# A graph network kernel: where messages are biased, selected and summed in its four recurrent steps

**Trace summary.** One profiled execution on the slowest core, in us unless ns is written; L12 is line 12 of the kernel. 1 busy time (PEld: TensorE's weight loads), 2 busy tenths in 40 slices (PEclk: granted clock), 3 DMA queues, 4 the chain that ended last, 5 costly groups with the idle time before them and its releaser, 6 DMA issues. The chain is left out here.

```text
span 6515.9 us, 70304 instructions
## 1 busy us (share of the span) xinstructions
PE 4228.4 (65%) x13088; PEld 2107.9 (32%) x13088; DVE 4370.6 (67%) x6372; ACT 2723.7 (42%) x4465; POOL 4292.8 (66%) x3977
## 2 busy tenths in 40 slices
PE   0028888377777777887888788879978880112321
PEld 0014444143444333443444344434434440001110
DVE  3868888387878786776777677768866664445432
ACT  0346666255555554444444444445533331111000
POOL 2878777733333326776777677677767767774777
PEclk9999999688888888999999899989989995555555
DMA  2876645244444433433344343345445552222331
GB/s 77 299 256 211 201 164 168 64 161 135 159 138 146 151 127 113 113 115 100 109 116 117 95 115 113 111 119 141 140 113 146 145 144 69 72 72 81 106 98 57
DMA packets 701758, 843.04 MB, mean 129 GB/s; under 512 B 183378, under 2 KB 339525, under 8 KB 701647
## 3 DMA queue, kind: packets, MB, share of 16 engines
q1 hardware_dynamic: 572286, 716.54, 33.9%
q0 software_dynamic: 129360, 125.36, 9.4%
HBM read 420.11 MB, written 425.30 MB: 130 GB/s over the span
## 5 line engine op out<-in xcount | busy, mean ns | idle before, releaser
L380 POOL DMA_INDIRECT step_g<-f_rows,lab_i x1568 | 1742.7, 1111 | 659.1 <-issue 476.8
L760 POOL DMA_INDIRECT nd_g<-h_and_label,src_i x392 | 419.7, 1071 | 699.1 <-DVE sgn_t L1056 592.2
L1345 DVE COPY_PREDICATED step_msg<-step_mask,step_p_w 128x512 f32<-128x512 uint8 x588 | 427.7, 727 | 530.6 <-ACT step_p_w L1290 499.6
L1247 PE MATMUL step_p_w<-step_gT,wT 128*128 128x512 f32 x1568 | 747.4, 599 | 3.4 <-ACT step_gT L1259 2.7
L736 POOL DMA_INDIRECT nd_xg<-in_x,dst_i x392 | 450.4, 1149 | 237.1 <-issue 119.1
L778 PE MATMUL nd_p_r<-nd_fT,wT 128*128 128x512 f32 x588 | 354.9, 688 | 279.9 <-DVE nd_fT L1027 263.3
L1899 POOL DMA_INDIRECT out<-attend_o,last_i x392 | 407.3, 1039 | 178.7 <-issue 119.2
L380 POOL DMA_INDIRECT logits_g<-h_rows,lab_i x392 | 413.1, 1054 | 153.1 <-issue 119.2
L380 POOL DMA_INDIRECT typed_g<-h_rows,lab_i x392 | 406.9, 1038 | 154.4 <-issue 119.2
L751 POOL DMA_INDIRECT h_and_label<-slot,lab_at x392 | 421.4, 1075 | 126.1 <-issue 123.4
L913 ACT ACTIVATE nd_cand<-nd_pre,bias 128x512 f32<-128x512 f32 x392 | 281.9, 719 | 423.7 <-DVE nd_pre L1012 423.7
(11 more groups left out here) (272 smaller groups left out, 9865.9 us busy)
## 6 DMA issues: line engine op xcount, KB each, us to landing
f_rows<-nd_ro SPq DMA_DIRECT2D x294, 256.0 KB
h_rows<-nd_cen SPq DMA_DIRECT2D x98, 512.0 KB
step_mask<-masks SPq DMA_DIRECT2D x392, 128.0 KB
step_fT<-f_turned SPq DMA_DIRECT2D x196, 256.0 KB
f_turned<-step_fn SPq DMA_DIRECT2D x147, 256.0 KB, 2.0
f_rows<-step_rows SPq DMA_DIRECT2D x147, 256.0 KB
h_and_label<-nd_hx SPq DMA_DIRECT2D x49, 528.0 KB
f_rows<-nd_h SPq DMA_DIRECT2D x49, 512.0 KB, 3.0
```

The source lines that it names most:

```text
L380: nc.gpsimd.indirect_dma_start(out=g[:, c % RING, j, :], out_offset=None, in_=table, in_offset=bass.IndirectOffsetOnAxis(ap=idx[:, 8 * c + ...
L760: nc.gpsimd.indirect_dma_start(out=g[:, c % 2, j, :], out_offset=None, in_=m.ht, in_offset=bass.IndirectOffsetOnAxis(ap=m.src_i[:, 8 * c + ...
L1247: pe.matmul(p_w[k % 2][:], lhsT=m.wT[:, WK + k, :], rhs=gT[:, h], start=True, stop=True).then_inc(s_w, 1)
L1345: nc.vector.copy_predicated(msg[:, h], mask[:, h, k], p_w[k % 2][:]).then_inc(s_sel, 1)
```

**Old kernel.**

| | before |
|---|---|
| median of 3 runs | 6526.3 us (6524.91 to 6544.19) |
| the profiled execution, its time and its span | 6518.16 us, 6515.9 us |
| busy over the whole span: TensorE, VectorE, ScalarE, GpSimd | 4228.4, 4370.6, 2723.7, 4292.8 us |
| first and last gather of the four steps start at | 2480.3 us, 4790.6 us |
| from 3100 to 3700 us (600 us): busy TensorE, VectorE, ScalarE, GpSimd | 502.9, 428.7, 280.9, 447.9 us |
| granted TensorE clock there, as a share of full | 0.96 |
| a pair of 128x512 gate matmuls as one row of the timeline | 1.02 us, pairs starting 0.86 us apart |

**Reference program.**

```python
def step(feat, _):
    transformed = jnp.einsum('nd,khd->knh', feat, W) + b[:, None, :]     # K = 4 edge types
    msgs = transformed[etypes, src]
    a = jax.ops.segment_sum(msgs, dst, num_segments=num_nodes)
    gi, gh = a @ w_ih.T + b_ih, feat @ w_hh.T + b_hh
    i_r, i_z, i_n = jnp.split(gi, 3, axis=-1)
    h_r, h_z, h_n = jnp.split(gh, 3, axis=-1)
    r, z = jax.nn.sigmoid(i_r + h_r), jax.nn.sigmoid(i_z + h_z)
    n = jnp.tanh(i_n + r * h_n)
    return (1.0 - z) * n + z * feat, None
feat, _ = jax.lax.scan(step, h, None, length=4)
```

**Modification.** The message of type 0 is biased in place in its own PSUM bank (two banks, by parity of the chunk). The products of types 1 to 3 go one after the other through one bank, and ScalarE writes them with their bias to SBUF (`wb`); VectorE selects them into the PSUM message, and its scans read the message from PSUM. Turned input rows and finished rows share the bank `p_t`. VectorE does the update of chunk j - 2 ahead of the scan of chunk j - 1, and the orders of TensorE and ScalarE are shifted to match.

```diff
--- before.py
+++ after.py
@@ -1114,21 +1114,21 @@
         g = sb("g", [P, RING, 8, D])
         gT = sb("gT", [P, 2, L])
         mask = sb("mask", [P, 2, 4, L], U8)
-        msg = sb("msg", [P, 2, L])
+        wb = sb("wb", [P, 3, L])
         aT = sb("aT", [P, 2, L])
         carry = sb("carry", [P, 1])
         fT = sb("fT", [P, 2, L])
         rg = sb("rg", [P, L])
         zg = sb("zg", [P, L])
+        cand = sb("cand", [P, L])
         pre = sb("pre", [P, L])
-        cand = sb("cand", [P, L])
         dif = sb("dif", [P, L])
         fn = sb("fn", [P, 2, L])
         rows = sb("rows", [P, 2, 8, D])
         p_t = ps("p_t")
-        p_w = [ps(f"p_w{k}") for k in range(2)]
+        p_m = [ps(f"p_m{h}") for h in range(2)]
+        p_w = ps("p_w")
         p_r, p_z, p_n, p_i = ps("p_r"), ps("p_z"), ps("p_n"), ps("p_i")
-        p_o = ps("p_o")
         if last:
             x1T = sb("x1T", [P, 2, L])
         s_init = sem("init")
@@ -1195,56 +1195,61 @@
         def _(pe):
             def body(j, q):
                 h = q % 2
+                f, agg = fT[:, 1 - h], aT[:, 1 - h]
                 if live(j, C):
                     pe.wait_ge(s_g[q], arrived(j, q, 8))
-                    if not is_below(j, 1):
-                        pe.wait_ge(s_gt, j)
+                    if not is_below(j, 3):
+                        pe.wait_ge(s_rows, j - 2)
                     settle(pe, s_tick)
                     turn(pe, p_t, g[:, q].rearrange("p j d -> p (j d)"), m.ident[:]).then_inc(s_t, 1)
                 if live(j - 1, C):
-                    f = fT[:, 1 - h]
                     pe.wait_ge(s_fl[1 - h], landed(j - 1, 1 - h, 1))
                     if not is_below(j - 1, 1):
                         pe.wait_ge(s_r, j - 1)
                         pe.wait_ge(s_pre, 2 * (j - 2) + 1)
-                        pe.wait_ge(s_z, j - 1)
                     pe.matmul(p_r[:], lhsT=m.wT[:, HR, :], rhs=f, start=True, stop=False)
                     pe.matmul(p_n[:], lhsT=m.wT[:, HN, :], rhs=f, start=True, stop=True)
+                if live(j, C):
+                    pe.wait_ge(s_gt, j + 1)
+                    if not is_below(j, 2):
+                        pe.wait_ge(s_scan, 4 * (j - 1))
+                    pe.matmul(p_m[h][:], lhsT=m.wT[:, WK, :], rhs=gT[:, h], start=True, stop=True).then_inc(s_w, 1)
+                    transform(j, h, 1)
+                if live(j - 1, C):
+                    if not is_below(j - 1, 1):
+                        pe.wait_ge(s_z, j - 1)
                     pe.matmul(p_z[:], lhsT=m.wT[:, HZ, :], rhs=f, start=True, stop=False)
-                if live(j, C):
-                    pe.wait_ge(s_gt, j + 1)
-                    for k in range(2):
-                        transform(j, h, k)
-                if live(j - 1, C):
-                    pe.wait_ge(s_scan, 4 * j)
-                    pe.matmul(p_r[:], lhsT=m.wT[:, IR, :], rhs=aT[:, 1 - h], start=False, stop=True).then_inc(s_gates, 1)
-                    if not is_below(j - 1, 1):
-                        pe.wait_ge(s_pre, 2 * (j - 1))
-                    pe.matmul(p_i[:], lhsT=m.wT[:, IN, :], rhs=aT[:, 1 - h], start=True, stop=True).then_inc(s_gates, 1)
-                    pe.matmul(p_z[:], lhsT=m.wT[:, IZ, :], rhs=aT[:, 1 - h], start=False, stop=True).then_inc(s_gates, 1)
-                if live(j, C):
-                    for k in range(2, 4):
-                        transform(j, h, k)
                 if live(j - 2, C):
                     pe.wait_ge(s_f, j - 1)
-                    if not is_below(j - 2, 1):
+                    if live(j, C):
+                        pe.wait_ge(s_gt, j + 1)
+                    elif is_last(j - 2, C):
                         pe.wait_ge(s_rows, j - 2)
                     settle(pe, s_tick)
                     if last:
                         for k in range(4):
-                            mm = pe.matmul(p_o[:, k * P:(k + 1) * P], lhsT=fn[:, h, k * P:(k + 1) * P], rhs=m.center[:], start=True, stop=True)
+                            mm = pe.matmul(p_t[:, k * P:(k + 1) * P], lhsT=fn[:, h, k * P:(k + 1) * P], rhs=m.center[:], start=True, stop=True)
                     else:
-                        mm = turn(pe, p_o, fn[:, h], m.ident[:])
+                        mm = turn(pe, p_t, fn[:, h], m.ident[:])
                     mm.then_inc(s_o, 1)
+                if live(j, C):
+                    transform(j, h, 2)
+                if live(j - 1, C):
+                    pe.wait_ge(s_scan, 4 * j)
+                    pe.matmul(p_r[:], lhsT=m.wT[:, IR, :], rhs=agg, start=False, stop=True).then_inc(s_gates, 1)
+                    if not is_below(j - 1, 1):
+                        pe.wait_ge(s_pre, 2 * (j - 1))
+                    pe.matmul(p_i[:], lhsT=m.wT[:, IN, :], rhs=agg, start=True, stop=True).then_inc(s_gates, 1)
+                    pe.matmul(p_z[:], lhsT=m.wT[:, IZ, :], rhs=agg, start=False, stop=True).then_inc(s_gates, 1)
+                if live(j, C):
+                    transform(j, h, 3)
 
             def transform(c, h, k):
-                if k == 2:
-                    pe.wait_ge(s_wb, 4 * c + 1)
-                elif k == 3:
-                    pe.wait_ge(s_sel, 3 * c + 1)
+                if k > 1:
+                    pe.wait_ge(s_wb, 4 * c + k)
                 elif not is_below(c, 1):
-                    pe.wait_ge(s_sel, 3 * (c - 1) + 2 + k)
-                pe.matmul(p_w[k % 2][:], lhsT=m.wT[:, WK + k, :], rhs=gT[:, h], start=True, stop=True).then_inc(s_w, 1)
+                    pe.wait_ge(s_wb, 4 * c)
+                pe.matmul(p_w[:], lhsT=m.wT[:, WK + k, :], rhs=gT[:, h], start=True, stop=True).then_inc(s_w, 1)
 
             staged(pe, C, 2, body)
 
@@ -1258,10 +1263,15 @@
                         act.wait_ge(s_w, 4 * (j - 1))
                     nc.scalar.copy(gT[:, h], p_t[:]).then_inc(s_gt, 1)
                     act.wait_ge(s_w, 4 * j + 1)
-                    if not is_below(j, 2):
-                        act.wait_ge(s_scan, 4 * (j - 1))
-                    nc.scalar.activation(msg[:, h], p_w[0][:], ACT.Identity, bias=m.bias[:, B_K:B_K + 1]).then_inc(s_wb, 1)
+                    nc.scalar.activation(p_m[h][:], p_m[h][:], ACT.Identity, bias=m.bias[:, B_K:B_K + 1]).then_inc(s_wb, 1)
                     with_bias(j, 1)
+                if live(j - 2, C):
+                    act.wait_ge(s_o, j - 1)
+                    if not is_below(j - 2, 2):
+                        act.wait_ge(s_rs[h], landed(j - 4, h, 1))
+                    nc.scalar.copy(rows[:, h].rearrange("p j d -> p (j d)"), p_t[:]).then_inc(s_rows, 1)
+                if live(j, C):
+                    with_bias(j, 2)
                 if live(j - 1, C):
                     act.wait_ge(s_gates, 3 * (j - 1) + 1)
                     if not is_below(j - 1, 1):
@@ -1271,23 +1281,18 @@
                     if not is_below(j - 1, 1):
                         act.wait_ge(s_dif, 2 * (j - 1))
                     nc.scalar.activation(zg[:], p_z[:], ACT.Sigmoid, bias=m.bias[:, B_Z:B_Z + 1]).then_inc(s_z, 1)
-                if live(j - 1, C):
                     act.wait_ge(s_pre, 2 * j)
                     if not is_below(j - 1, 1):
                         act.wait_ge(s_f, j - 1)
                     nc.scalar.activation(cand[:], pre[:], ACT.Tanh, bias=m.bias[:, B_IN:B_IN + 1]).then_inc(s_cand, 1)
                 if live(j, C):
-                    with_bias(j, 2)
                     with_bias(j, 3)
-                if live(j - 2, C):
-                    act.wait_ge(s_o, j - 1)
-                    if not is_below(j - 2, 2):
-                        act.wait_ge(s_rs[h], landed(j - 4, h, 1))
-                    nc.scalar.copy(rows[:, h].rearrange("p j d -> p (j d)"), p_o[:]).then_inc(s_rows, 1)
 
             def with_bias(c, k):
                 act.wait_ge(s_w, 4 * c + k + 1)
-                nc.scalar.activation(p_w[k % 2][:], p_w[k % 2][:], ACT.Identity, bias=m.bias[:, B_K + k:B_K + k + 1]).then_inc(s_wb, 1)
+                if not is_below(c, 1):
+                    act.wait_ge(s_sel, 3 * (c - 1) + k)
+                nc.scalar.activation(wb[:, k - 1], p_w[:], ACT.Identity, bias=m.bias[:, B_K + k:B_K + k + 1]).then_inc(s_wb, 1)
 
             staged(act, C, 2, body)
 
@@ -1297,13 +1302,13 @@
 
             def body(j, q):
                 h = q % 2
+                if live(j - 2, C):
+                    update(j - 2, h)
                 if live(j - 1, C):
                     dve.wait_ge(s_sel, 3 * j)
                     if not is_below(j - 1, 2):
                         dve.wait_ge(s_gates, 3 * (j - 2))
-                    scan_chunk(nc, dve, Chain(dve, s_scan, 4 * (j - 1)), j - 1, mask[:, 1 - h, 0], msg[:, 1 - h], aT[:, 1 - h], carry)
-                if live(j - 2, C):
-                    update(j - 2, h)
+                    scan_chunk(nc, dve, Chain(dve, s_scan, 4 * (j - 1)), j - 1, mask[:, 1 - h, 0], p_m[1 - h], aT[:, 1 - h], carry)
                 if live(j, C):
```

(24 more changed lines are left out.)

**Effect.** Faster: a run takes 0.75% less time than it did.

| | before | after |
|---|---|---|
| median | 6525.6 us (6523.09 to 6544.19, 4 runs) | 6482.01 us (6474.99 to 6484.71, 4 runs) |
| ratio to before | | 0.9925, 95% interval 0.9905 to 0.9945 |
| span of the profiled execution | 6515.9 us | 6473.2 us |
| busy TensorE, VectorE, ScalarE, GpSimd | 4228.4, 4370.6, 2723.7, 4292.8 us | 4200.3, 4319.1, 2751.9, 4219.7 us |

The kernel is 43.6 us faster. In the text, "before" and "after" are the kernels before and after the change. The first fence is from the page of after: the gathers, which before were busy 1742.7 us, and the selects.

What follows compares the result with a forecast made beforehand. GpSimd's gathers were taken as the bound, 11.32 us a chunk; 60 us less stretch, part given back through the dependence loop and single bank, left 35 us gain: 6526 - 35 = 6491 us, predicted as 6490, range 6425 to 6570.

Steps and rivals of the forecast that it cites:

- GpSimd paces the four steps: In the four steps GpSimd's gathers, not the edited engines, set the pace: 2219.5 us, 11.32 us for each of 196 chunks.
- The main cause: Gathers beside the scans: scans leave the class reading two SBUF tensors; stretch 0.6 instead of 0.9 us a chunk, 60 us less.
- The selects join the class that stretches gathers: On VectorE, three selects of about 0.73 us each now read two SBUF tensors; time in that class 4.6 to 4.3 us.
- Shorter pieces cost less: On GpSimd, a gather caught by a 0.7 us instruction loses less than one caught by a scan (1.28 us each).
- A loop of dependences comes near the gathers' pace: Across TensorE, ScalarE and VectorE, gate matmuls through scans and hand-overs take 10.9 us together, giving back part of the gain.
- TensorE's wait for ScalarE at the one bank for transforms: At the single transform bank, TensorE also waits for ScalarE; no separate size was given.
- The strongest way to the other side: Loop and single bank become the bound, 11.7 us a chunk instead of 11.3: 75 us more, 6600 us; chance of slower 0.28.

**Why the prediction was right, and where its sizes were off.**

The forecast was 6490 us; the kernel went from 6525.6 to 6482.0 us.

**GpSimd paces the four steps: right.** Its gathers follow each other with issue gaps alone in both kernels. In the first three steps a chunk takes 11.3 to 11.4 us before and 10.9 us after, and TensorE waits for the last gather of nearly every chunk.

**The main cause, shown: the change takes the two segment scans off a second SBUF read, and the gathers beside them stop stretching.** The sum of the gathers fell from 1742.7 to 1670.2 us, where the prediction had 60 us less. It expected 0.3 us in each of the 196 chunks; it was 0.49 us in the 147 chunks of the first three steps and 0.01 in the last step. With the message alone put back in SBUF, and all orders and banks as after the change, it rose to 1775.3 us and the kernel to 6571.7 us, 0.5% slower than before the change (0.35 to 0.68%). Beside scans that read PSUM a gather takes 1.00 us; before, those that overlapped both scans averaged 0.36 us above that. VectorE's scan itself takes the same 1.27 to 1.28 us either way.

**The selects join the class that stretches gathers: right, and they now hold most of what is left.** A gather can be put down to the VectorE instruction with two SBUF inputs that was running 0.18 us after its start (the last section has the count). By it the scans held 287 gathers before, 94.0 us beyond 1.00 us each, and the update 230, 82.7 us. After the change the selects hold 275, 85.3 us, and the update 71, 16.3 us. So 94.0 us went with the scans and 66.4 us with the update, and the selects gave 85.3 us back. The update loses its part because the last select now runs right ahead of it: a gather held by that select ends inside the update, and the next one starts near the update's end. With the message back in SBUF it is the same (18.9 us on the update). With the update moved ahead in the kernel before, where the selects read PSUM, the update still held 62.9 us. So its part fell mainly because the selects in front of it now read SBUF. No run has all the new orders with selects that read PSUM, so the net price of moving the selects is not measured.

**Shorter pieces cost less (a gather caught by a select loses less than one caught by a scan): right for the longest loss, hardly for the mean.** The longest gather fell from 1.98 to 1.51 us. But a gather that was held lost 0.33 us on average beside a scan and 0.31 beside a select. The sum fell mainly because fewer gathers were held, 346 and not 517.

**A loop of dependences comes near the gathers' pace: right as a mechanism, mis-sized in the last step.** Predicted was one loop of 10.9 us for all steps (gate matmuls, sigmoid, tanh, last biased copy, last select, update, scans), costing 25 of 60 us; the 25 was not worked out. In the first three steps it stays hidden at 10.9 us a chunk, and the order of VectorE's work keeps it there: with the update behind the scan in the changed kernel a chunk took 14.1 us and the kernel 7032 us. The term that was too small is the update of the last step. It has one more addition of 0.69 us in the loop, which the sum left out; the loop became 11.52 us against gathers every 11.14. That step pays 17.7 us more than before the change (599.4 against 581.7 us, drain included), all of it in the drain, and its gathers gained nothing: 427.3 us before, 426.7 after. Without that addition the step took 566.7 us and the kernel 6454.9 us. TensorE's wait for ScalarE at the one bank for transforms, which was also to cost something, came to 6.2 us in all four steps, on TensorE and not on the path of the gathers.

**The balance.** Gathers 72.5 us less, drains of the first three steps 12.7 us more, drain of the last step 18.4 us more: 41.4 us, against 35 predicted and 43.6 measured. Both gain and give-back were taken about a fifth too small, and that the difference came out close is luck. The drains of the first three steps grow with the new orders and not with where the message lies: with it back in SBUF they were 35.5, 34.8 and 33.6 us, before the change 30 to 31.

**The strongest way to the other side (loop and single bank take 11.7 us a chunk and become the bound, 6600 us): wrong for this kernel, real beside it.** In the last step the loop did take 11.52 us, but the ring of four took up the lag, and GpSimd never waited for a slot. The update moved ahead in the kernel before the change, and nothing else, costs 3.4%.

**What to carry to other kernels.**

Where GpSimd's indirect DMAs pace a stage, look at which VectorE instructions read two SBUF tensors: here moving one input of the longest of them to PSUM gained time although the scans themselves got no faster. What joins that class in exchange, and what runs right behind it, decides how much is left of the gain. Then sum the loop of dependences for every variant of the stage, the last with its extra instruction too, for the gain ends where that loop begins. A reordering is judged by that loop, and a sum made at full TensorE clock is too small once the loop makes TensorE wait.

**What the runs showed of the hardware.**

A gather lost time at one moment only. I took each gather's start plus 0.18 us and asked of the timeline whether a VectorE instruction with two SBUF tensor inputs was running then. For every gather longer than 1.06 us one was: 517 of 517 before the change, 346 of 346 after it, 581 of 581 with the message back in SBUF. The reverse holds less strictly: of the other gathers, 69 of 1051, 109 of 1222 and 108 of 987 had one as well. The timeline shows why for the kernel before: in 49 of the 69 that instruction had begun at most 0.27 us earlier, that is, at most 0.1 us ahead of the gather, and the other 20 came in its last 0.07 us, where little is left to lose. Every stretched gather of that kernel had one that had begun at least 0.28 us earlier. A stretched gather ends 0.81 us after that instruction's end where it is a scan, 0.86 where it is a select of the changed kernel, and 0.87 where it is of the update (medians, with nearly all between 0.8 and 0.9): in the kernel before, a scan from 3004.27 to 3005.55 us held a gather that started at 3004.56 until 3006.36. So the loss is what is left of the instruction at that moment, not a share of its length; at the most it was 0.98 us beside a scan and 0.51 beside a select.

The Trainium skill, page "SBUF — State Buffer", section "SBUF: two separate sides", says that VectorE and GpSimd share one pair of ports as an exclusive lock. A VectorE instruction with two SBUF inputs, against a GpSimd operation that reads SBUF, or that GpSimd operation holds it for its whole length, whichever starts first, and the other is blocked. The gathers read their row numbers (`lab_i`) from SBUF. By that rule a scan with one input in PSUM leaves the gathers alone, and the trace agrees: 1.00 us for a gather beside such a scan, against 1.80 us beside a scan of two SBUF tensors. It also agrees for the 49 gathers that began before the instruction or just behind its start and went free.

TensorE's granted clock was lower where the loop made it wait: from 2600 to 3000 us it was 1.00 in the changed kernel, 0.97 in the kernel before, 0.93 with the update moved ahead in the kernel before, 0.86 with the update moved back in the changed one. Pairs of matmuls of 1.84 to 1.92 us, beside 1.02, show the lower of the two levels, 1.2 and 2.4 GHz (granted 0.50 from 2911 to 2913 us, with the update moved back in the changed kernel, and 1.00 from 2914 us on). Ahead of them TensorE had been idle 1.5 to 2.0 us in each chunk with the update moved ahead, and 2.6 to 2.9 us with it moved back. In the kernel before the change it was idle up to 2.5 us in a chunk, at 0.97, so the longest idle stretch alone does not decide. The Trainium skill, page "TensorE: Matmul & The Clock Gate", section "What's actually happening", says that throttled is the default and that activity releases it. The rows are in keeping with it: the clock fell behind idle time and came back with the matmuls. By an estimate from the mean clocks of 0.93 and 0.86, the half clock costs up to 0.9 us of a chunk of 12.5 us, and up to 2.0 us of one of 14.1 us. Both reorderings cost 0.8 and 1.6 us a chunk beyond their sums at full clock; no run shows that the clock is all of it.
